# Graph layer with per-type means: prelude reordered, casts and type mask on GpSimd, counts added on 128 partitions through memory, 16 pairs of slots

### Which function is being tuned?

```python
h = jnp.maximum(_layernorm(x, axis=-1), 0.0)
hW = jnp.einsum('nd,tdf->tnf', h, W_edge) + b_edge[:, None, :]
msg = hW[etypes, src]
seg = dst * T + etypes
counts = jax.ops.segment_sum(ones, seg, num_segments=N * T)
msg = msg / counts[seg][:, None]
agg = jax.ops.segment_sum(msg, dst, num_segments=N)
hN = jnp.einsum('nd,tdf->tnf', h, W_node) + b_node[:, None, :]
out = x + relu(hN[ntypes, jnp.arange(N)] + agg)
```

### Which lines change?

The prelude runs in another order: the variances are treated in three parts instead of two, and the cast of the edge lists, the high halves of chunks 0 and 1, and the node type mask move from VectorE to GpSimd, ahead of the first gather. The halves of the counts are stored to memory each by itself, come back on 128 partitions and are added and clamped there; the clamped ones return to bsel by memory again, and ScalarE's copy of the bias rows has its own step. The first block's quarters move by one pair. The ring has 16 pairs of slots.

```diff
-    SLOTS = 12
+    SLOTS = 16
...
         def act_node_out(act, b, p):
...
-            nc.scalar.activation(bs[0:40, p, :], bsel[0:40, bass.ds(b * P, P)], ACT.Copy)
...
+        def act_bias(act, b, p):
+
+            nc.scalar.activation(bs[0:40, p, :], bsel[0:40, bass.ds(b * P, P)], ACT.Copy).then_inc(bs_ready, 1)
...
-            return (2, 3, 4, 5) if b == 0 else (0, 1, 2, 3)
+            return (3, 4, 5, 6) if b == 0 else (0, 1, 2, 3)
...
-                sp.wait_ge(cnt_ready, 1)
-                sp.dma_start(cnt_table.rearrange("b t n -> t b n"),
-                             cnt[:, 0:NB * P].rearrange("t (b n) -> t b n", n=P)).then_inc(cnt_moved, 16)
-                sp.wait_ge(cnt_moved, 16)
+                sp.wait_ge(c_out, 2 * CITERS + 1)
+                sp.wait_ge(c_out_v, 2 * CITERS + 1)
                 wide = "b t n -> (b t n)"
-                sp.dma_start(rc_w, cnt_table.rearrange(wide).rearrange("(p c) -> p c", p=P)).then_inc(cnt_moved, 16)
+                for q in range(2):
+                    sp.dma_start(cnt_tables[q].rearrange("b t n -> t b n"),
+                                 cnt_q[q][:, 0:NB * P].rearrange("t (b n) -> t b n", n=P)).then_inc(cnt_moved, 16)
+                sp.wait_ge(cnt_moved, 32)
+                for q, part in enumerate((rc_w, rc_w2)):
+                    sp.dma_start(part, cnt_tables[q].rearrange(wide).rearrange("(p c) -> p c", p=P)).then_inc(cnt_back, 16)
+                sp.wait_ge(ind_ready, 1)
+                sp.dma_start(ind_table.rearrange(wide).rearrange("(p c) -> p c", p=P), rc_w2).then_inc(ind_moved, 16)
                 sp.wait_ge(rc_ready, 1)
                 sp.dma_start(piece_table.rearrange("k (p c) -> p k c", p=P), rc_p[:, :, :]).then_inc(rc_stored, 16)
+                sp.wait_ge(ind_moved, 16)
+                sp.dma_start(bsel[0:R, :].rearrange("t (b n) -> t b n", n=P),
+                             ind_table.rearrange("b t n -> t b n")).then_inc(ind_in, 16)
...
             nc.gpsimd.memset(S[:, :, :], 0.0).then_inc(zeroed_s, 1)
+            pool.wait_ge(meta_in, 16 * 11)
+            nc.gpsimd.tensor_copy(meta_f[:, :, :], meta_i[:, :, :]).then_inc(meta_cast, 1)
             nc.gpsimd.memset(bsel[0:64, :], 0.0).then_inc(zeroed_s, 1)
+            for c in range(2):
+                pool.wait_ge(relu_done, c + 1)
+                nc.gpsimd.tensor_copy(hh[:, 5 * c:5 * c + 5, 0:D], hf[:, 5 * c:5 * c + 5, :]).then_inc(hi_pool, 1)
...
+            nc.gpsimd.tensor_scalar(bsel[32:32 + K, :], nt_row[32:32 + K, :], kcol[32:32 + K, :], None,
+                                    ALU.is_equal).then_inc(rows_masked, 1)
+            pool.wait_ge(rows_masked, 1)
...
-        PARTS = [slice(0, 15), slice(15, NB)]
+        PARTS = [slice(0, 10), slice(10, 20), slice(20, NB)]
...
-                act.wait_ge(rstd_ready, 1 if c < 3 else 2)
+                act.wait_ge(rstd_ready, c // 2 + 1)
...
-            for c in range(3):
-                chunk(c)
+            chunk(0)
+            chunk(1)
             variance(0)
+            chunk(2)
+            inverse(0)
             chunk(3)
-            inverse(0)
+            variance(1)
             chunk(4)
-            variance(1)
-
-            dve.wait_ge(meta_in, 16 * 11)
-            nc.vector.tensor_copy(meta_f[:, :, :], meta_i[:, :, :]).then_inc(meta_cast, 1)
+            variance(2)
             inverse(1)
+            inverse(2)
...
                 def counts_sum():
-                    dve.wait_ge(c_out, 2 * CITERS + 1)
-                    dve.wait_ge(c_out_v, 2 * CITERS + 1)
-                    nc.vector.tensor_tensor(cnt[:, 0:NB * P], cnt[:, 0:NB * P], cnt_q[1][:, 0:NB * P],
-                                            ALU.add).then_inc(cnt_ready, 1)
-
-                def counts_present():
-                    dve.wait_ge(cnt_ready, 1)
-                    nc.vector.tensor_scalar(bsel[0:R, :], cnt[:, 0:NB * P], 1.0, None, ALU.min).then_inc(ind_ready, 1)
+                    dve.wait_ge(cnt_back, 32)
+                    nc.vector.tensor_tensor(rc_w, rc_w, rc_w2, ALU.add).then_inc(cvec, 1)
+                    dve.wait_ge(cvec, 1)
+                    nc.vector.tensor_scalar(rc_w2, rc_w, 1.0, None, ALU.min).then_inc(ind_ready, 1)
...
-                        if first and LATE + u == CITERS:
+                        if first and LATE + u == CITERS + 2:
                             counts_sum()
-                        if first and LATE + u == CITERS + 1:
-                            counts_present()
-                        if first and LATE + u == CITERS + 3:
                             counts_inverse()
```

More of the change, by code:

```diff
@@ L71, in gnn_layer @@
     h_table = nc.dram_tensor("h_table", (NB * P, 2 * D), F16, kind="Internal").ap()
-    cnt_table = nc.dram_tensor("cnt_table", (NB, R, P), F32, kind="Internal").ap()
+    cnt_tables = [nc.dram_tensor(f"cnt_table{q}", (NB, R, P), F32, kind="Internal").ap() for q in range(2)]
+    ind_table = nc.dram_tensor("ind_table", (NB, R, P), F32, kind="Internal").ap()
     rc_table = nc.dram_tensor("rc_table", (NB, R, P), F32, kind="Internal").ap()
@@ L97, in gnn_layer @@
         cnt_q = [union_b[0:R, 0:CN], union_a[0:R, 0:CN]]
-        cnt = cnt_q[0]
         rc_w = union_a[:, CN:CN + RCW]
+        rc_w2 = union_a[:, CN + RCW:CN + 2 * RCW]
         rcb = union_b[:, :].rearrange("p (q t n) -> p q t n", q=2, t=R)
@@ L183, in gnn_layer @@
         xpad_set = sem("xpad_set")
+        row_padded = sem("row_padded")
+        rows_masked = sem("rows_masked")
         x_in = [sem(f"x_in{c}") for c in range(5)]
@@ L197, in gnn_layer @@
         cnt_zeroed = sem("cnt_zeroed")
-        cnt_ready = sem("cnt_ready")
         cnt_moved = sem("cnt_moved")
+        cnt_back = sem("cnt_back")
         ind_ready = sem("ind_ready")
+        ind_moved = sem("ind_moved")
+        ind_in = sem("ind_in")
+        hi_pool = sem("hi_pool")
+        bs_ready = sem("bs_ready")
         meta_tr = sem("meta_tr")
@@ L354, in pe_out_node @@
             pe.wait_ge(hn_ready, b + 2)
+            pe.wait_ge(bs_ready, b + 1)
             if into is out_ps:
@@ L582, in _ @@
             nc.gpsimd.memset(S[:, :, :], 0.0).then_inc(zeroed_s, 1)
+            pool.wait_ge(meta_in, 16 * 11)
+            nc.gpsimd.tensor_copy(meta_f[:, :, :], meta_i[:, :, :]).then_inc(meta_cast, 1)
             nc.gpsimd.memset(bsel[0:64, :], 0.0).then_inc(zeroed_s, 1)
+            for c in range(2):
+                pool.wait_ge(relu_done, c + 1)
+                nc.gpsimd.tensor_copy(hh[:, 5 * c:5 * c + 5, 0:D], hf[:, 5 * c:5 * c + 5, :]).then_inc(hi_pool, 1)
+            pool.wait_ge(ntrow_in, 16)
+            pool.wait_ge(row_padded, 1)
+            pool.wait_ge(zeroed_s, 2)
+            pool.wait_ge(hi_pool, 2)
+            nc.gpsimd.tensor_scalar(bsel[32:32 + K, :], nt_row[32:32 + K, :], kcol[32:32 + K, :], None,
+                                    ALU.is_equal).then_inc(rows_masked, 1)
+            pool.wait_ge(rows_masked, 1)
             pool.wait_ge(src_ready, 1)
@@ L650, in std @@
                 nc.scalar.activation(vv[:, 2, PARTS[part]], vv[:, 0, PARTS[part]], ACT.Sqrt).then_inc(std_ready, 1)
+            for s in (zeroed, hn_ready, fetched):
+                act.sem_inc(s, 1)
             std(0)
@@ L655, in _ @@
             relu(1)
+            std(2)
             relu(2)
@@ L667, in _ @@
             nc.scalar.activation(nt_t[:, :], misc[:, 0:NB], ACT.Copy).then_inc(et_out, 1)
-            for s in (zeroed, hn_ready, fetched):
-                act.sem_inc(s, 1)
             act.wait_ge(consts, 6)
@@ L692, in _ @@
                 act.wait_ge(mask_ready, 1)
+                act.wait_ge(rows_masked, 1)
                 act_node(act, 0, 0)
@@ L695, in _ @@
                                      ACT.Copy).then_inc(count_set, 1)
-                act.wait_ge(ind_ready, 1)
                 def body(i, first):
@@ L702, in body @@
                         act_node(act, b + 1, (g + 1) % 2)
+                        if b == 0:
+                            act.wait_ge(ind_in, 16)
+                        act_bias(act, b, g % 2)
                         if b >= 1:
@@ L709, in _ @@
                 act_node_out(act, NB - 1, 0)
+                act_bias(act, NB - 1, 0)
             with act.Else():
                 act.wait_ge(mask_ready, 1)
+                act.wait_ge(rows_masked, 1)
                 def sweep(b):
@@ L724, in one @@
                     act_node_out(act, b, p)
+                    act_bias(act, b, p)
                     act_zero(act, b, p)
@@ L733, in _ @@
         def _(pe):
+            for s in (node_mm, out_mm):
+                pe.sem_inc(s, 2)
+            pe.sem_inc(fetch_mm, 1)
+            pe.sem_inc(pair_mm, BODY)
+            for s in (c_mm, g_mm):
+                pe.sem_inc(s, 1)
             pe.wait_ge(consts, 3)
@@ L749, in _ @@
             pe.wait_ge(src_ready, 1)
[L750 to L755, removed]
             pe.wait_ge(flag_ready, 1)
@@ L884, in _ @@
             last.then_inc(xpad_set, 1)
```

(48 more changed lines are left out.)

### What did one profiled run look like?

The page is one execution under the profiler, slowest core; times in us unless marked ns, Lnnn a source line. Parts: engine busy times, 40 slices in busy tenths (PEclk is TensorE's granted clock), DMA queues, the critical chain, the costliest instruction groups (busy, mean ns, idle before and its releaser), DMA issues.

```text
span 533.1 us, 9961 instructions
## 1 busy us (share of the span) xinstructions
PE 431.5 (81%) x3218; PEld 325.3 (61%) x3218; DVE 370.9 (70%) x988; ACT 172.3 (32%) x401; POOL 381.6 (72%) x386
## 2 busy tenths in 40 slices
PE   0229986799999997887988888788798788688797
PEld 0228863577777775664766665566577566466576
DVE  6986659588788887666758666667667766676551
ACT  1942146052432442312413314232232421422300
POOL 9067778777777777777777777777777777777720
PEclk9855556899999999998989999999999999999989
DMA  6371113222222222222222222222222222222210
GB/s 173 87 193 50 51 50 70 78 62 65 61 61 63 66 56 61 61 57 59 62 55 65 63 54 63 60 60 58 65 62 61 55 59 62 56 54 56 57 31 10
DMA packets 29120, 34.56 MB, mean 65 GB/s; under 512 B 7055, under 2 KB 22603, under 8 KB 29022
## 3 DMA queue, kind: packets, MB, share of 16 engines
q0 software_dynamic: 11808, 24.21, 17.6%
q1 hardware_dynamic: 15962, 8.96, 6.3%
q10 hardware_dynamic: 1296, 0.71, 0.5%
HBM read 30.10 MB, written 3.75 MB: 63 GB/s over the span
## 4 chain that ended last, share of the span: by engine, by line
PE 77%; issue 12%; DVE 5%; DMA 3%; ACT 1%; SPq 1%; DVEq 0%; ACTq 0%
PE acc L785 22%; PE out_ps L376 16%; PE misc L294 11%; PE out_ps L358 9%; PE acc L427 6%; PE node_ps L347 4%; PE node_ps L769 3%; PE misc L769 2%; PE out_ps L360 2%; DMA xs<-in_x_dram 2%; ACT union_a L640 1%; PE out_ps L769 1%; DVE S L1069 1%; PE misc L376 1%; SPq L503 1%
## 5 line engine op out<-in xcount | busy, mean ns | idle before, releaser
L491 POOL DMA_INDIRECT G<-h_table,src_t x369 | 367.9, 997 | 128.6 <-issue 105.4
L785 PE MATMUL acc<-oh,G 128*128 128x384 f16 (+1 forms) x784 | 140.2, 304 | 54.1 <-issue 53.2
L1069 DVE TENSOR_TENSOR S<-S,acc 128x384 f32 x196 | 107.8, 550 | 80.5 <-PE acc L785 79.8
L785 PEld LDWEIGHTS acc<-oh,G 128*128 128x128 f16 x784 | 68.7, 100 | 119.2 <-issue 86.2
L1060 DVE TENSOR_SCALAR oh<-iota,seg 128x224 f16<-128x224 f16 (+1 forms) x396 | 104.1, 319 | 6.5 <-issue 6.3
L376 PE MATMUL out_ps<-w_all,union_a 128*128 128x128 f32 x768 | 94.2, 276 | 0.0
L453 DVE TENSOR_TENSOR union_a<-S,acc 128x512 f32<-128x512 f32 (+1 forms) x100 | 67.0, 675 | 38.1 <-PE acc L427 25.3
L376 PEld LDWEIGHTS out_ps<-w_all,union_a 128*128 128x128 f32 x768 | 89.5, 192 | 0.4 <-DVE union_a L453 0.4
L294 PE MATMUL misc<-hh,union_c 128*128 128x256 f16 x575 | 76.1, 277 | 0.0
L322 ACT ACTIVATE dg<-id,wmask 128x128 f16<-128x128 f16 x200 | 60.8, 389 | 0.0
L329 ACT ACTIVATE bs<-bsel 40x128 f32<-40x128 f32 x25 | 7.7, 309 | 163.7 <-PE node_ps L347 158.1
(11 more groups left out here) (112 smaller groups left out, 234.4 us busy)
## 6 DMA issues: line engine op xcount, KB each, us to landing
G<-h_table,src_t POOLq DMA_INDIRECT x369, 2.5
h_table<-hh SPq DMA_DIRECT2D x5, 320.0 KB, 2.6
out_dram<-os SPq DMA_DIRECT2D x24, 64.0 KB
src_row<-in_src_dram SPq DMA_DIRECT2D x23, 64.0 KB, 3.1
xs<-in_x_dram SPq DMA_DIRECT2D x4, 320.0 KB, 5.1
w_all<-in_L_gnn_W_node_dram SPq DMA_DIRECT2D x1, 512.0 KB
piece_table<-rc_p SPq DMA_DIRECT2D x1, 300.0 KB, 2.4
union_b<-piece_table SPq DMA_DIRECT2D x12, 24.0 KB
```

Of the source, the lines that this page charges most:

```text
L491: nc.gpsimd.indirect_dma_start(out=G[:, slot, :], out_offset=None, in_=h_table[:, :], in_offset=bass.IndirectOffsetOnAxis(ap=index, axis=0 ...
L785: last = nc.tensor.matmul(window[:, :, 0:w], G[:, 2 * g_slot + a, part * D:(part + 1) * D], oh[:, o, a, 0:R * w].rearrange("p (t n) -> p t ...
L1069: nc.vector.tensor_tensor(span, span, bank_of(("pair", pair))[:, 0:R * W].rearrange("p (t n) -> p t n", n=W), ALU.add).then_inc(s_add, 1)
```

### What were the times without the change?

| what | value |
|---|---|
| median of 3 runs | 535.81 us (530.5 to 536.62) |
| profiled execution: time, span | 534.88 us, 533.1 us |
| busy: TensorE, VectorE, ScalarE, GpSimd | 81%, 70%, 32%, 72% |
| L491, the gathers | 369, 367.9 us busy, mean 997 ns |
| idle of GpSimd before gathers put down to issue | 105.4 us, 346 times, longest 0.3 |
| the same, put down to TensorE's L785 (a slot comes free) | 7.6 us, 22 times, longest 1.2 |
| TensorE busy, 40 to 67 us, granted clock | 27.0 of 27 us, 0.50 |
| TensorE busy, 133 to 200 us, granted clock | 66.3 of 67 us, 1.00 |
| TensorE busy, 200 to 300, 300 to 400, 400 to 500 us | 84.8, 83.0, 80.8 us of 100 |

### Did it help?

New time over old: 1.0039, so close to no change.

The changed kernel took 536.33 us (median of 42 runs), the kernel before 534.35 us in the same comparison; the ratio is 1.0039, with a 95% interval of 1.0024 to 1.0055. One of the 42 runs, 562.79 us at a mean granted clock of 0.727, fell in a slower state and is left out of the ratio. The profiled execution of the changed kernel took 535.96 us, with a span of 534.2.

What follows compares the result with a forecast made beforehand. GpSimd's stream of gathers was taken to bound the kernel. Earlier start 1.2, stretched gathers 5 and slots 1.0 made 7.2 us off 535.8, or 528.6 us, range 524 to 534.

Steps and rivals of the forecast that it cites:

- the one on the prelude: Before the first gather: last part of h ready at about 24.2 us instead of 25.42, a gain of 1.2 us.
- The step on the stream of gathers: From first gather to last: 5 us back from stretched gathers and 1.0 us from waits for slots.
- 5 us of stretched gathers: Three gathers lengthened beside VectorE's type mask, sum of counts and clamp lost 5.6 us; 5 us expected back.
- 1.0 us of slots: GpSimd's real waits for free slots during the gathers, about 1.0 us, expected to be saved.
- The round trips through memory: Stores and reloads through memory claimed off the path, with 16 pairs of slots ahead; no cost in the sum.
- The rival that the prediction named: GpSimd's casts and mask 2-3 times slower than memset, h late, gathers about 9 us later: 539 us; no own chance.
- the 0.81 for a change within 2%: Whole kernel time: chance 0.81 of staying within 2%, against 0.15 faster and 0.04 slower by over 2%.

### Why was the prediction wrong?

The step that failed is the one on the prelude. It said that GpSimd's new casts and mask cost about 9 us at the pace of a memset and end before h is ready, and it put at nothing what they cost VectorE, so that the gathers would start 1.2 us earlier. They started 10.9 us later, at 40.90 us instead of 30.04.

**The main cause** is the node type mask on GpSimd. It takes 8.38 us for 3200 columns, 2.6 ns a column, where the memset of S took 7.24 us for 8576 columns, 0.84 ns each; and a VectorE operation on 128x5 elements, in the middle of the chain that makes h, lasts 7.93 us instead of 0.17, until the mask ends. (At the memset's pace the columns of the casts and the mask, 6144 in all, give 5.2 us, or 8.0 with the 2.8 us memset of bsel that was there before; the prediction's "about 9" was not far from that. The casts and the mask measured 11.4.) With the mask alone put back on VectorE the kernel took 530.42 us against 533.7 before, ratio 0.9932, where the whole change had 1.0039, and the first gather began at 32.06 us. With the mask alone moved to GpSimd in the kernel before, it took 541.88 us, ratio 1.0122, and a VectorE operation of 128x10 elements lasted 8.02 us. With the same mask cut into eight operations, the same VectorE operation took 0.37 us. The hold is 7.8 of the 10.9 us; another 1.1 us is a VectorE operation on 128x10 elements that took 1.88 us beside GpSimd's memset of bsel and a cast, where it took 0.82 with the mask back on VectorE; the rest is the new order, below.

The Trainium skill says, on the page "SBUF — State Buffer" in "Who interferes with whom", that VectorE and GpSimd share a pair of ports which is locked for a whole instruction: a VectorE instruction with two SBUF inputs contends with a GpSimd instruction that reads SBUF, one in a two-port mode with any, and whoever issues second blocks fully. The traces agree on the whole: the mask began 0.23 us before the held operation in the changed kernel, which ended 0.22 us before the mask; with the mask alone moved the held one ended 0.04 us after it, and work in pieces let VectorE through. Two points stay open. No view shows which mode an operation ran in, so for the held TENSOR_SCALAR operations the two-port mode is not shown. And a two-input operation of 128x5 that began 0.03 us after the mask took only 0.17 us; the profile's spans on GpSimd are rough, and no run settles it.

**The same effect was read on one side only.** The prediction had seen that a long VectorE operation stretches a gather of GpSimd: 0.94 us became 2.50, 3.50 and 2.43 us beside operations of 1.88, 3.48 and 1.81 us. It did not turn this round. The trace of before had a row for that as well: under the memset of S, a VectorE operation on 15 columns took 1.70 us and ended at 11.82 us, 0.03 us after the memset, where 10 columns took 0.17 us. The rows of the kernel before:

```profile
4.55 7.24 POOL L582 MEMSET S<- 128x8576 f32 x1
...
10.12 1.70 DVE L897 TENSOR_SCALAR vv<-mv 128x15 f32<-128x15 f32 x1
...
15.62 0.17 DVE L897 TENSOR_SCALAR vv<-mv 128x10 f32<-128x10 f32 x1
```

**The new order of the prelude, with the casts on GpSimd, lost time too**, 1.8 us where 1.2 were to be won: the first gather began at 32.06 us with the mask back on VectorE, at 30.29 with the whole prelude of before. The last part of h was ready at 26.50 us against 25.64, not at 24.2. In the trace with the mask back, a VectorE operation took 1.42 us beside GpSimd's cast, another 0.82 us beside its memset of bsel, and the third group's square root came behind ScalarE's activations; none of the three was tried alone. From there the gather followed after 5.6 us instead of 4.7; the stores of h, now issued within 3.9 us instead of 5.0, took 3.4 us to land in the median instead of 2.6. That their crowding is the reason was not tried.

**The step on the stream of gathers was right.** 5 us of stretched gathers and 1.0 us of slots were expected back; from the first gather to the end of the last it took 473.05 us instead of 480.97, 7.9 less. The three stretched gathers (5.6 us) and one late slot (0.93 us) are gone; the remaining 1.4 us is within what the other gathers vary: their time over 0.94 us summed to 12.7 to 16.6 us in the six profiled kernels. With the prelude of before in full, and so with one gather stretched again, this part alone gave 0.9905 (0.9868 to 0.9942), or 4.5 us between the medians; 5.0 us would be the two other stretched gathers and the slot. The larger ring was not tried by itself: the kernel with the mask alone moved, which kept 12 pairs, lost nothing on slots, so the waits for slots leave it 0.93 us at most.

**The round trips through memory were off the path**, as expected: ScalarE waited 12.0 us for the clamped counts, but no gather after it waited for a slot.

**The tail** was not in the sum. It was 22.1 us before and 20.3 after; in that run of before 16 matmuls took 2.96 us in it instead of 2.02 and the granted clock of 505 to 520 us was 0.89 instead of 1.00. With two groups of matmuls right behind them (0.79 instead of 0.49 us and 1.00 instead of 0.69) this is about 1.6 of the 1.8 us. The mask in pieces had the same clock of 0.89 there and 2.74 us for those matmuls, so the drop is not tied to the old way of the counts. Still, the two kernels with the old way had tails of 22.1 and 23.5 us and the four with the new one 19.6 to 20.9, one execution each, so whether the change shortens the tail is open.

**The rival that the prediction named** came close: GpSimd's work two or three times slower than its memset, gathers about 9 us late, 539 us. The mask did run at three times the memset's time a column, the start was 10.9 us late, and the kernel took 536.33 us. Its reason was only half of it: GpSimd's pace, and not the hold on VectorE, was to make h late. 539 us lay outside the range of 524 to 534 us; it had no chance of its own, and falls under the 0.81 for a change within 2%. That class came true, but not by the mechanism forecast.

### What carries over to other kernels?

Before moving an operation from VectorE to an idle GpSimd, look in the trace for short VectorE operations that end together with a long GpSimd one: they show that the move takes VectorE's time as well, for GpSimd's duration, which was 4.5 times as long here (8.38 us for 1.88). Such work belongs where VectorE has nothing urgent, or in pieces (1.3 to 2.5 us each here), if at all. In a kernel paced by gathers that GpSimd issues, the long VectorE operations on 8 and 16 partitions lengthened gathers; the same data spread over 128 partitions hardly did. Length alone does not do it: beside a VectorE reciprocal of 2.65 us on 128x400 elements, two gathers of the kernel before took their usual 0.94 us.

### What was not expected of the hardware?

GpSimd's operations differ widely in pace: a cast of 128x1664 took 1.58 us (0.95 ns a column), the comparison of 8x3200 took 8.38 us (2.6 ns), though it works on 8 partitions only. Which part of this is the kind of operation, no run shows.

The granted clock that the profile gives did not match the pace of the matmuls while the counts ran. In the kernel before it was 0.50 from 40 to 67 us (the 1.2 GHz level), in the changed one 1.00 from 44 to 72 us (2.4 GHz). TensorE's operations there, first before, then after, and with them a later row of the changed kernel:

```profile
41.32 1.19 PE L785 MATMUL acc<-oh,G 128*128 128x384 f16 x4
42.45 1.74 PE L769 MATMUL misc<-union_c 128*16 128x44 f16 x20
```
```profile
65.68 1.20 PE L823 MATMUL acc<-oh,G 128*128 128x384 f16 x4
66.81 1.74 PE L807 MATMUL misc<-union_c 128*16 128x44 f16 x20
...
105.35 0.69 PE L823 MATMUL acc<-oh,G 128*128 128x384 f16 x4
```

One step of the loop took 5.64 us in both (41.32 to 46.96 and 65.68 to 71.32). The 44-column matmuls alone could be too small to show a clock, but the large ones show one: the same four matmuls took 1.20 us at 65.68 and 0.69 us at 105.35, both under a granted clock of 1.00, and 1.19 us in the kernel before at 0.50. All six kernels had this pace in the count phase, three with 0.50 in the view and three with 1.00. That fits the slower level in every kernel, and the 1.00 is not borne out. Before a granted clock is used in an argument, it is worth comparing the length of one and the same matmul in two stretches. What the count phase would take at the higher level, no run shows.
